# Macaron block: last down products of the first FFN by token halves, norm of batch 2 ahead of the first unit, first attention phase reordered

### Which function is being tuned?

```python
# L0_attn_hidden_states: (4, 256, 512) f32; 32 heads of 16, one shared key/value head
x = L0_attn_hidden_states
x = x + 0.5 * _L0_ffn_ref(_layernorm(x), ...ffn weights...)
x = x + _L0_attn_ref(_layernorm(x), Wqkv, Wo)
x = x + 0.5 * _L0_ffn_ref(_layernorm(x), ...ffn weights...)
return x

def _layernorm(x, axis=-1, eps=1e-05):
    m = jnp.mean(x, axis=axis, keepdims=True)
    v = jnp.var(x, axis=axis, keepdims=True)
    return (x - m) / jnp.sqrt(v + eps)

# _L0_attn_ref(hidden_states, Wqkv, Wo)
qkv = hidden_states @ Wqkv
scores = jnp.einsum('bqhd,bkd->bhqk', q, k) * scale
scores = jnp.where(causal[None, None], scores + alibi[None], NEG_INF)
probs = jax.nn.softmax(scores, axis=-1)
attn = jnp.einsum('bhqk,bkd->bqhd', probs, v).reshape(B, S, H)
return attn @ Wo

# _L0_ffn_ref: 4-bit weights, INTER = 1376
w_gu = _dequant(qweight_gu, qzeros_gu, scales_gu, g_idx_gu)
inter = jnp.einsum('bsh,hf->bsf', x, w_gu)
gate, up = (inter[..., :INTER], inter[..., INTER:])
h = jax.nn.silu(gate) * up
w_d = _dequant(qweight_down, qzeros_down, scales_down, g_idx_down)
return jnp.einsum('bsf,fh->bsh', h, w_d)
```

### What was edited?

The down products of the last two column tiles of s = 1 are issued by token halves: tiles 0 and 1 of both columns first, then 2 and 3. VectorE updates the residual of tiles 0 and 1, computes moments and reciprocal deviations of batch 2 alone (`rstds(1, 0)`) and writes its two normalised tiles before the first maxima unit of batch 1. That batch's 12 units take a new distribution over the steps of phase 0: one instead of two ahead of the loop, and the last two at step 9. The transposes of batch 2 move from step 3 to 2 and its query projections from steps 4 to 7 to 3 to 6. For batch 3 the xn tiles are written ahead of `k_low`, the transposes go from step 9 to 10, and the first query projection runs in one piece at step 11. The transposed maxima of batch 1 move from step 9 to 10 and their DMA from 10 to 11; in the list of ScalarE it stands behind `q_high`. Update and moments of tiles 2 and 3 come at steps 0 and 3, their deviations at step 5.

```diff
--- before.py
+++ after.py
@@ -290,9 +290,13 @@
         def score_units(b, n):
 
 
-            first = 2 + n if b == 1 else 4 * n // 3
-            count = 1 + (n == 8) if b == 1 else 1 + (n % 3 == 2)
-            return [] if b >= B or n > 8 else range(first, first + count)
+            if b == 1:
+                return ([], [1], [2], [3], [4], [5], [6, 7], [8], [9], [10, 11], [], [])[n]
+            return [] if b >= B or n > 8 else range(4 * n // 3, 4 * n // 3 + 1 + (n % 3 == 2))
+
+        def max_step(b):
+
+            return 10 if b == 0 else 9
 
         def ln_bank(b, t):
 
@@ -788,18 +792,18 @@
 
 
 
-                if (b, n) in ((0, 3), (0, 9)):
-                    x_copy(2 + (n == 9), 0)
-                    x_copy(2 + (n == 9), 1)
-                if (b, n) in ((0, 5), (0, 7), (0, 11)):
-                    q_high(2 + (n == 11), int(n == 7))
+                if (b, n) in ((0, 2), (0, 10)):
+                    x_copy(2 + (n == 10), 0)
+                    x_copy(2 + (n == 10), 1)
+                if (b, n) in ((0, 4), (0, 6), (0, 11)):
+                    q_high(2 + (n == 11), int(n == 6))
                 if (b, n) == (1, 1):
                     q_high(3, 1)
                 if (b, n) in ((0, 8), (1, 2)):
                     k_high(b + 2)
-                if n == 9 and b + 1 < B:
+                if b + 1 < B and n == max_step(b):
                     max_high(b + 1)
-                if n == 10 and b + 1 < B:
+                if b + 1 < B and n == max_step(b) + 1:
                     max_to_rows(b + 1)
                 if b == B - 1 and n in (8, 10):
                     act.wait_ge(a_st, 2 * NU * (B - 1))
@@ -839,11 +843,16 @@
                 for t in tiles:
                     st.did(nc.vector.bn_aggr(mv[:, t, :], stats[:, t % 4, :]))
 
-            def rstd_seed(half):
-
-                a, u, y = nwt[:, 0, :], nwt[:, 1, :], rstd[:, 4 * half:4 * half + 4]
-                st.wait()
-                st.did(nc.vector.tensor_scalar(a, mv[:, 4 * half:4 * half + 4, 1], EPS, None, ALU.add))
+            def rstd_parts(half, pair):
+
+                lo, count = (4 * half, 4) if pair is None else (4 * half + 2 * pair, 2)
+                return nwt[:, 0, 0:count], nwt[:, 1, 0:count], rstd[:, lo:lo + count], mv[:, lo:lo + count, 1]
+
+            def rstd_seed(half, pair=None):
+
+                a, u, y, var = rstd_parts(half, pair)
+                st.wait()
+                st.did(nc.vector.tensor_scalar(a, var, EPS, None, ALU.add))
                 st.wait()
                 st.did(nc.vector.tensor_scalar(u.bitcast(I32), a.bitcast(I32), 1, None,
                                                ALU.logical_shift_right))
@@ -852,9 +861,9 @@
                                                ALU.mult, ALU.add))
                 st.did(nc.vector.tensor_scalar(a, a, -0.5, None, ALU.mult))
 
-            def rstd_step(half):
-
-                a, u, y = nwt[:, 0, :], nwt[:, 1, :], rstd[:, 4 * half:4 * half + 4]
+            def rstd_step(half, pair=None):
+
+                a, u, y, _ = rstd_parts(half, pair)
                 st.wait()
                 st.did(nc.vector.tensor_tensor(u, y, y, ALU.mult))
                 st.wait()
@@ -863,10 +872,10 @@
                 st.did(nc.vector.scalar_tensor_tensor(out=y, in0=u, scalar=1.5, in1=y, op0=ALU.add,
                                                       op1=ALU.mult))
 
-            def rstds(half):
-                rstd_seed(half)
+            def rstds(half, pair=None):
+                rstd_seed(half, pair)
                 for _ in range(3):
-                    rstd_step(half)
+                    rstd_step(half, pair)
                 st.wait()
 
             def xn_tile(n, tile, spread=False):
@@ -1226,36 +1235,35 @@
                     k_low(1)
                 units(2)
             max_low(0)
+            ffn_out(1, range(2))
+            dve.wait_ge(x_upd, 6)
+            moments(range(4, 6))
+            rstds(1, 0)
+            xn_tile(tile_no("attn", 2, 0), 4)
+            xn_tile(tile_no("attn", 2, 1), 5)
             maxima(1, 0)
-            maxima(1, 1)
 
             def between(b, n):
 
 
 
-                if (b, n) in ((0, 5), (0, 7), (0, 11)):
-                    q_low(2 + (n == 11), int(n == 7))
+                if (b, n) == (0, 8):
+                    xn_tile(tile_no("attn", 3, 0), 6)
+                    xn_tile(tile_no("attn", 3, 1), 7)
+                if (b, n) in ((0, 4), (0, 6), (0, 11)):
+                    q_low(2 + (n == 11), int(n == 6))
                 if (b, n) == (1, 1):
                     q_low(3, 1)
                 if (b, n) in ((0, 8), (1, 2)):
                     k_low(b + 2)
                 if b == 0:
                     if n == 0:
-                        ffn_out(1)
+                        ffn_out(1, range(2, 4))
+                    if n == 3:
                         dve.wait_ge(x_upd, 8)
-                        moments(range(4, 6))
-                    if n == 1:
                         moments(range(6, 8))
-                        rstd_seed(1)
-                    if n == 2:
-                        for _ in range(3):
-                            rstd_step(1)
-                        st.wait()
-                        xn_tile(tile_no("attn", 2, 0), 4)
-                        xn_tile(tile_no("attn", 2, 1), 5)
-                    if n == 8:
-                        xn_tile(tile_no("attn", 3, 0), 6)
-                        xn_tile(tile_no("attn", 3, 1), 7)
+                    if n == 5:
+                        rstds(1, 1)
                 if b >= 1 and n in ((6, 8) if b == B - 1 else (9, 11)):
                     attn_out(b - 1, int(n > 6 if b == B - 1 else n > 9))
                 if b == B - 1:
@@ -1362,7 +1370,7 @@
                                                start=(k == 0 and q == 0), stop=(k == KT - 1 and q == 2))
                 ins.then_inc((gate_ok, up_ok)[gu], 1)
 
-            def down(s, p):
+            def down(s, p, tiles=range(4)):
                 n, j = NJ * s + p, jt(s, p)
                 pe.wait_ge(h_hi, n + 1)
                 pe.wait_ge(h_lo, n + 1)
@@ -1376,14 +1384,15 @@
                 if s == 2 and p == 0:
                     pe.wait_ge(a_norm, NO * B)
                     pe.wait_ge(xt_lo, 12)
-                for t in range(4):
+                for t in tiles:
                     for q, (a, b) in enumerate(PARTS):
                         ins = nc.tensor.matmul(acc[t][:, :], hs[0:jw(j), n % 2, a, t * P:(t + 1) * P],
                                                w_d[0:jw(j), j, b, :],
                                                start=(p == 0 and q == 0), stop=(p == NJ - 1 and q == 2))
                     if p == NJ - 1 and t < 3:
                         ins.then_inc(sum_ok, 1)
-                ins.then_inc(down_ok, 1)
+                if tiles[-1] == 3:
+                    ins.then_inc(down_ok, 1)
 
             def project_kv(b):
 
@@ -1512,21 +1521,22 @@
 
 
 
-                if (b, n) in ((0, 3), (0, 9)):
-                    if n == 3:
-                        pe.wait_ge(x_upd, 8)
+                if (b, n) in ((0, 2), (0, 10)):
+                    if n == 2:
+                        pe.wait_ge(x_upd, 6)
                     else:
                         pe.wait_ge(a_qlo, 6)
                         pe.wait_ge(a_kp, 6)
                         pe.wait_ge(a_vp, 6)
                     for t in range(2):
-                        transposes(tile_no("attn", 2 + (n == 9), t), ln_bank(2, t))
-                if b == 0 and n in (4, 5, 6, 7):
-                    h, half = divmod(n - 4, 2)
+                        transposes(tile_no("attn", 2 + (n == 10), t), ln_bank(2, t))
+                if b == 0 and n in (3, 4, 5, 6):
+                    h, half = divmod(n - 3, 2)
                     project_q(2, h, range(4 * half, 4 * half + 4))
-                if (b, n) in ((0, 10), (0, 11), (1, 0), (1, 1)):
-                    h, half = b, n % 2
-                    project_q(3, h, range(4 * half, 4 * half + 4))
+                if (b, n) == (0, 11):
+                    project_q(3, 0)
+                if (b, n) in ((1, 0), (1, 1)):
+                    project_q(3, 1, range(4 * n, 4 * n + 4))
                 if (b, n) in ((0, 8), (1, 2)):
                     project_kv(b + 2)
                 if b >= 1:
@@ -1591,8 +1601,10 @@
                 unit(0)
                 gate_up(1, j, 1)
                 unit(1)
-                if j >= 1:
+                if 1 <= j < NJ - 1:
                     down(1, j - 1)
+                if j == NJ - 1:
+                    down(1, j - 1, range(2))
                 if j == 4:
                     pe.wait_ge(a_kp, 2)
                     pe.wait_ge(a_vp, 2)
@@ -1602,9 +1614,10 @@
                 unit(2)
                 if j == NJ - 1:
                     max_transposes(0)
+            down(1, NJ - 1, range(2))
+            down(1, NJ - 2, range(2, 4))
+            down(1, NJ - 1, range(2, 4))
             scores(1, 0)
```

(2 more changed lines are left out.)

### What does the profiler show before the change?

One profiled execution on the slowest core, in us unless ns is written; L12 is line 12 of the kernel. 1 busy time (PEld: TensorE's weight loads), 2 busy tenths in 40 slices (PEclk: granted clock), 3 DMA queues, 4 the chain that ended last, 5 costly groups with the idle time before them and its releaser, 6 DMA issues.

```text
span 608.1 us, 7322 instructions
## 1 busy us (share of the span) xinstructions
PE 552.9 (91%) x2808; PEld 416.1 (68%) x2808; DVE 335.9 (55%) x681; ACT 159.8 (26%) x286; POOL 90.6 (15%) x115
## 2 busy tenths in 40 slices
PE   1399999999999999969798989889999999999997
PEld 1278777778778777637674445347688887888885
DVE  5888999866321344575569698786111345111112
ACT  1242332322111011323344544554011112111110
POOL 4677000000410000011122222331000000000000
PEclk9999999999999999959799999889999999999999
DMA  7489411089257392203574000002970001000001
GB/s 210 151 248 293 139 32 37 13 234 429 97 99 133 80 112 28 39 1 80 99 133 76 4 1 4 3 0 70 321 214 1 0 2 55 15 1 1 0 1 69
DMA packets 40555, 53.61 MB, mean 88 GB/s; under 512 B 10733, under 2 KB 28247, under 8 KB 39865
## 3 DMA queue, kind: packets, MB, share of 16 engines
q1 hardware_dynamic: 35680, 42.23, 27.4%
q0 software_dynamic: 2656, 10.57, 5.3%
q10 hardware_dynamic: 2184, 0.35, 0.4%
HBM read 36.86 MB, written 16.07 MB: 87 GB/s over the span
## 4 chain that ended last, share of the span: by engine, by line
PE 53%; DVE 14%; issue 1%; ACT 1%; DMA 1%; ACTq 1%
PE bank L1361 25%; PE bank L1381 12%; DVE nm L1119 5%; PE bank L1413 4%; DVE den L1178 2%; PE bank L1443 2%; PE bank L1486 2%; PE bank L1472 2%; PE bank L1506 2%; PE bank L1438 1%; PE bank L1331 1%; DVE xn L880 1%; PE bank L1394 1%; DVE x L962 1%; PE bank L1398 1%
## 5 line engine op out<-in xcount | busy, mean ns | idle before, releaser
L1381 PE MATMUL bank<-w_d,hs 128*128 128x512 f32 (+1 forms) x528 | 128.5, 392 | 2.6 <-DVE hs L953 1.3
L947 DVE TENSOR_TENSOR hf<-sil,bank 128x512 f32<-128x512 f32 (+1 forms) x44 | 30.2, 685 | 163.2 <-PE bank L1361 163.0
L1381 PEld LDWEIGHTS bank<-w_d,hs 128*128 128x128 f32 (+1 forms) x528 | 98.3, 188 | 26.0 <-issue 4.2
L1361 PE MATMUL bank<-xt,w_far 128*128 128x512 f32 (+1 forms) x384 | 92.3, 394 | 0.0
L1361 PE MATMUL bank<-xt,w_mid 128*128 128x512 f32 x384 | 90.1, 390 | 0.0
L1361 PEld LDWEIGHTS bank<-xt,w_mid 128*128 128x128 f32 x384 | 72.0, 188 | 14.9
L1361 PEld LDWEIGHTS bank<-xt,w_far 128*128 128x128 f32 (+1 forms) x384 | 69.4, 181 | 18.0
L1361 PE MATMUL bank<-xt,w_near 128*128 128x512 f32 x288 | 69.7, 398 | 9.7 <-DVE w_near L916 9.4
L1119 DVE TENSOR_REDUCE nm<-bank 128x2 f32<-128x512 f32 (+1 forms) x96 | 61.7, 683 | 28.8 <-PE bank L1443 28.4
L1361 PEld LDWEIGHTS bank<-xt,w_near 128*128 128x128 f32 x288 | 55.0, 193 | 22.2 <-issue 10.7
L666 ACT ACTIVATE sil<-bank 128x512 f32<-128x512 f32 (+1 forms) x44 | 26.3, 597 | 134.4 <-PE bank L1361 134.4
(11 more groups left out here) (149 smaller groups left out, 626.7 us busy)
## 6 DMA issues: line engine op xcount, KB each, us to landing
gate_up_part<-w_mid SPq DMA_DIRECT2D x1, 4096.0 KB, 15.7
q_rows<-qst SPq DMA_DIRECT2D x16, 256.0 KB, 5.1
w_mid<-gate_up_part SPq DMA_DIRECT2D x4, 1024.0 KB, 8.5
gate_up_part<-w_far SPq DMA_DIRECT2D x1, 3840.0 KB, 24.2
qp_a<-q_rows SPq DMA_DIRECT2D x24, 128.0 KB, 4.5
w_far<-gate_up_part SPq DMA_DIRECT2D x3, 1024.0 KB, 9.8
raw_d<-in_L_ffn_qweight_down SPq DMA_DIRECT2D x10, 256.0 KB, 3.3
x<-in_L_attn_hidden_states SPq DMA_DIRECT2D x8, 256.0 KB, 5.0
```

What stands on the lines that cost most here:

```text
L947: nc.vector.tensor_tensor(hf[0:jw(jt(s, p)), n % 2, :], sil[0:jw(jt(s, p)), n % 2, :], up_ps[0:jw(jt(s, p)), :], ALU.mult).then_inc(h_ok, 1)
L1361: ins = nc.tensor.matmul(ps[0:jw(j), :], w_gu(a, k, gu, j), xt[:, b, k, :], start=(k == 0 and q == 0), stop=(k == KT - 1 and q == 2))
L1381: ins = nc.tensor.matmul(acc[t][:, :], hs[0:jw(j), n % 2, a, t * P:(t + 1) * P], w_d[0:jw(j), j, b, :], start=(p == 0 and q == 0), stop=(p ...
```

### What were the times without the change?

| | |
|---|---|
| Time, median of 3 runs | 607.02 us (605.52 to 608.81) |
| Profiled execution | 609.84 us, span 608.1 us, mean granted clock 0.978 |
| TensorE matmul busy | 552.9 us, 91% |
| VectorE busy | 335.9 us, 55% |
| ScalarE busy | 159.8 us, 26% |
| GpSimd busy | 90.6 us, 15% |
| Chain that ended last | TensorE 53%, VectorE 14% |

### What was expected?

In the first attention phase no engine was taken as full; TensorE, though busy, stands still at handoffs. Minus 5, minus 4.5, plus 7 gave about minus 2.5 us: 604.5 us, range 599.0 to 610.0.

### Faster or slower?

The edit cost 0.84% of the run time.

The changed kernel is slower: 613.07 us (611.29 to 614.73, median of 14) against 608.21 us (604.70 to 611.72, 14 runs) for the kernel before, ratio 1.0084 with a 95% interval of 1.0062 to 1.0107, that is 5.1 us. Single executions of one kernel spread over some 3 us to either side, so the one profiled execution (span 611.0 us, 2.9 us over that of before) shows where time goes, and the timed ratios say how much.

The account below looks back on a forecast made before the run.

Parts of the forecast that it names:

- The loss by the late DMA: At the next batch's first product: a wait of about 4.7 us, then a slow stretch of about 2.2 us, 7 us given back.
- The gain: In the first attention phase: 5 us from removed waits and the second slow stretch, another 4 to 5 us at the start.
- The wait of 0.99 us ahead of the first maxima unit of batch 1: Before the first unit, TensorE's 0.99 us wait was claimed gone, filled by the down products.
- The small operations of the second pair: In the norm of the second pair: no separate cost booked, only 1 us of new waits in all.
- The norm of batch 3: At the second norm pair: the 3.16 us wait gone, xn being made ahead of k_low, with 1 us of new waits.
- The slow clock: After the two long idles: some 5.0 and 2.2 us lost; the second stretch gone, perhaps only half of the first left.
- The strongest way to be slower: Clock falls at the first gap, stays low ten microseconds or more after the 4.7 us stall too: about 611 us; slower 0.16.

### Why was the prediction wrong?

The main cause of the outcome: the changed order sends the transposed maxima of batch 1 to their rows too late. The four transfers are issued at the last step of the phase, behind ScalarE's wait for the query projection of batch 3. TensorE waits 5.35 us for them and then runs 4.6 us at a granted clock of 0.65. With the transfers issued one step earlier and 512 KB of constant rows held back until they had landed, the changed kernel took 0.9960 of the time before instead of 1.0084: 1.24%, about 7.5 us, hang on this. The kernel before, with nothing but those transfers issued late, took 1.0142.

The forecast was a sum: 9.5 us gained by the new order of norm and maxima, 7 us given back by the late DMA. The second term came true; the first did not, and that turned the sign.

Point by point:

- **The loss by the late DMA** was put at 7 us: a wait of 4.7 us and 2.2 us of slow clock. Measured in the profiled execution: a wait of 5.35 us, and 1.4 us by the lower clock up to the next shifted scores of batch 1, 6.8 us together. The mechanism was right for this kernel. The sum fits better than its parts: the wait was 0.65 us longer than forecast and the cost of the clock 0.8 us smaller. The forecast did not see the constant rows, which the sync engine issues at the last shifted scores of batch 0. In the changed kernel they were 3.85 us ahead of the maxima, whose four transfers took 2.97 us to issue and 2.8 us (median) to land; without the rows in flight they took 2.44 and 2.2 us. So the rows account for about 1 us of the wait (an estimate from these times). They matter more for the cure: with the transfers moved one step earlier, 0.7 us behind the rows, they took 4.29 us to issue and 5.4 us to land, and TensorE still waited 4.01 us. The Trainium skill, page "DMA: Bandwidth & Descriptors", section "Issuing engines are not separate DMA queues", says that DMAs of the scalar, sync and GpSimd engines run on the same 16 DMA engines and interleave. By that rule small transfers from ScalarE are no shelter from large ones of the sync engine, and the landing times of 5.4 and 2.2 us agree.
- **The gain** was put at 9.5 us. This is the step that failed. In the profiled execution TensorE was 3.4 us ahead at the end of the phase. With the late DMA and the collision mended the kernel won 0.4%, 2.4 us, with 1.04 us of wait left, about 3.5 us (an estimate). Four things were wrong in it:
  - *The wait of 0.99 us ahead of the first maxima unit of batch 1* was booked as gone, since down products fill it. The stretch with the last down products, the transposed maxima of batch 0 and that first unit, up to TensorE's next work, was not shortened: 7.9 us against 7.7. In it 0.29 us went to a wait for the hidden values and 0.47 us to one for the maxima DMA of batch 0. I took filling one wait with work for removing it.
  - *The small operations of the second pair* were charged at nothing. The change puts 2.7 us of reciprocal deviations for the tokens of batch 3 at step 5, right ahead of a maxima unit, with a long reciprocal behind. TensorE waited 0.76 and 2.58 us and then ran 4.1 us at a granted clock of 0.58. Moved to step 4, where VectorE waited 3.06 us anyway, they gave back 4.0 us in one pair of runs and 3.2 us in the other. This is the largest part that was left out.
  - *The norm of batch 3* had made TensorE wait 3.16 us in the kernel before. That wait became one of 1.99 us for maxima behind `k_low`, VectorE's part of the key projection, with a stretch of 5.8 us at 0.71 behind it; I had booked 1 us of new waits and full clock.
  - *The slow clock.* I multiplied TensorE's busy time by the missing share of the clock and booked 4.7 us of it as won (all of 2.2 us and half of 5.0). The mean granted clock of the stage did rise, from 0.80 to 0.93, but TensorE's busy time for it fell by 1.8 us only, from 42.45 to 40.62. Even with the late DMA, the collision and the small operations all mended (600.96 us, 0.9908 of the time before, clock 0.96) it is 38.70, 3.75 us under the kernel before. Busy time did not follow the clock in proportion. In the kernel before, the two products of one unit of shifted scores took 1.20 us at a granted clock of 0.50 (268.0 to 272.5 us) and 0.82 us at 1.00 (276.2 to 280.0 us):

```profile
269.62 1.20 PE L1472 MATMUL bank<-qp_a,kp 128*128 128x512 f32 x2
...
276.25 0.82 PE L1472 MATMUL bank<-qp_a,kp 128*128 128x512 f32 x2
```

- **The strongest way to be slower** was put at 611 us, above the stated range, with the clock falling at the first gap as before and staying low behind the late DMA. The end was near (613.07 us), the way to it only in part. The start went better than feared: its waits were 0.5 to 0.8 us, where 2.5 us idle and half of the slow clock had been booked, and the clock stayed full until 279.9 us. What spoiled the gain came in the middle, from VectorE. A chance of 0.16 for slower trusted a gain that no row had priced as a whole.

What stays open: whether the 1.99 us wait behind `k_low` can be hidden too, which was not tried. Why TensorE's busy time does not follow the clock in proportion is not shown. The move of the DMA by one step alone (1.0046) is not told from the changed kernel (1.0084) by their intervals; only with the constant rows held back as well is the difference clear, and holding them back alone was not tried.

### What carries over to other kernels?

When a step is moved to the end of a phase, list all that the phase's end releases, on every queue: here four 16 KB transfers were on the path, and 512 KB that nothing needed before the units of batch 3 were released by the same event. An in-order engine that issues a DMA issues it only after the waits in front of it: here the maxima were ready at 299.3 us and sent from 302.46. So a DMA that the next phase begins with goes ahead of such waits. Work moved off one gap of the bottleneck is free only where its engine already waits: small operations of 0.16 us each, 2.7 us in a row, ahead of the wrong handoff cost 3 to 4 us, which came back when they moved into a wait one step earlier.

### What did the runs show of the hardware?

- Two transfers of 256 KB, issued just ahead by the sync engine, slowed not only the landing of four 16 KB transfers (median 5.4 against 2.2 us) but also their issue by ScalarE: 4.29 against 2.44 us for the four, in which ScalarE did no work, so that its next exponentials began late. Issued 3.85 us ahead, they did much less: 2.8 us to land, 2.97 us to issue.
- A wait of TensorE of 2.58 us was followed by a granted clock of 0.58 to 0.60 for some 4 us in the changed kernel and in the one with the constant rows held back; after 1.23 us it stayed 1.00 over 4.2 us. After 5.35 us it was 0.65 over 4.6 us, after 6.19 us 0.50 over 5.74 us, after 1.04 us 1.00 over 4.6 us.
- With the same order and almost the same wait (2.59 us), the stretch behind ran at 0.50 for 4.8 us in the kernel with only the DMA moved, and TensorE's busy time for the whole stage was 42.26 against 40.62 us. So one execution's stage can differ by more than a microsecond from another's by the clock alone (an estimate from these two).
